# State-space stage with its decay in PSUM and more products on GpSimd; cross attention with folded query and key matrices

**Trace summary.** One profiled execution on the slowest core, in us unless ns is written; L12 is line 12 of the kernel. 1 busy time (PEld: TensorE's weight loads), 2 busy tenths in 40 slices (PEclk: granted clock), 3 DMA queues, 4 the chain that ended last, 5 costly groups with the idle time before them and its releaser, 6 DMA issues. The chain is left out here.

```text
span 3805.3 us, 48050 instructions
## 1 busy us (share of the span) xinstructions
PE 3331.1 (88%) x13206; PEld 1779.1 (47%) x13206; DVE 2103.4 (55%) x3459; ACT 2147.8 (56%) x4056; POOL 1113.1 (29%) x971
## 2 busy tenths in 40 slices
PE   3777787777999999998666999999999779999997
PEld 1222232224777777776222444444444444444443
DVE  3999999995666666665997333333434331111110
ACT  3566665664656565664555777777777442332332
POOL 2555544552222222211664333333333100000000
PEclk8888888888999999999987999999999989999999
DMA  3000000000000000000111000000000220000001
GB/s 163 9 17 17 17 14 17 11 14 17 16 20 15 20 15 20 15 18 22 42 44 46 10 12 17 12 17 12 15 14 12 78 94 14 22 17 19 22 17 58
DMA packets 63436, 99.94 MB, mean 26 GB/s; under 512 B 7168, under 2 KB 38032, under 8 KB 62864
## 3 DMA queue, kind: packets, MB, share of 16 engines
q1 hardware_dynamic: 63376, 99.23, 7.1%
HBM read 14.46 MB, written 4.19 MB: 5 GB/s over the span
## 5 line engine op out<-in xcount | busy, mean ns | idle before, releaser
L1274 POOL TENSOR_TENSOR d_pr<-d_pr,d_keep 128x512 f32<-128x512 f32 x256 | 320.1, 1271 | 567.0 <-ACT d_pr L1432 567.0
L235 PE MATMUL a_py<-a_prod,consts 128*128 128x512 f32 x512 | 342.9, 765 | 146.6 <-DVE a_prod L499 116.1
L217 POOL TENSOR_TENSOR a_bx<-a_bcopy,a_drive_u 128x512 f32<-128x512 f32 x256 | 347.6, 1361 | 355.3 <-ACT a_bcopy L406 314.5
L493 DVE TENSOR_TENSOR_SCAN a_state<-a_decay,a_bx 128x512 f32<-128x512 f32 x256 | 400.0, 1563 | 1.3 <-POOL a_bx L217 1.3
L688 POOL TENSOR_TENSOR b_pn<-b_e,b_inv 128x308 f32<-128x308 f32 x256 | 178.9, 699 | 695.8 <-DVE b_inv L852 694.0
L406 ACT ACTIVATE a_bcopy<-a_pb 128x512 f32<-128x512 f32 x256 | 151.0, 590 | 218.5 <-PE a_pb L249 203.8
L795 ACT ACTIVATE b_e<-b_e 128x308 f32<-128x308 f32 x256 | 117.7, 460 | 218.4 <-DVE b_e L861 218.2
L1827 PE MATMUL f_ph<-f_hb,wb 128*128 128x512 f32 x512 | 232.9, 599 | 6.3 <-ACT f_hb L1862 6.3
L235 PEld LDWEIGHTS a_py<-a_prod,consts 128*128 128x128 f32 x512 | 108.9, 235 | 266.4 <-DVE a_prod L499 184.6
L1827 PE MATMUL f_ph<-f_ha,wb 128*128 128x512 f32 x512 | 230.2, 598 | 2.3 <-DVE f_ha L1891 2.3
L1496 DVE TENSOR_SCALAR d_ln<-d_pn 128x512 f32<-128x512 f32 (+1 forms) x160 | 101.8, 636 | 197.8 <-PE d_pn L1327 197.8
(11 more groups left out here) (275 smaller groups left out, 7275.2 us busy)
## 6 DMA issues: line engine op xcount, KB each, us to landing
wb<-in_wb SPq DMA_DIRECT2D x1, 6714.0 KB, 33.6
x<-in_x SPq DMA_DIRECT2D x1, 4096.0 KB
a_xf<-x SPq DMA_DIRECT2D x16, 256.0 KB, 2.3
a_xt<-x SPq DMA_DIRECT2D x16, 256.0 KB, 2.3
x<-a_xo SPq DMA_DIRECT2D x16, 256.0 KB, 2.3
b_xf<-x SPq DMA_DIRECT2D x32, 128.0 KB, 2.0
b_xt<-x SPq DMA_DIRECT2D x32, 128.0 KB, 2.0
x<-b_xo SPq DMA_DIRECT2D x32, 128.0 KB, 2.0
```

The source lines that it names most:

```text
L217: gp.tensor_tensor(bx[:, k % 4, :], bcopy[:, k % 4, :], drive_u[:, p, :], ALU.mult).then_inc(*bxt.step("bx"))
L235: mm(py[:], S["ident"][:], prod[:, j % 4, :], start=j == 0, stop=j == SLOTS - 1).then_inc(*pey.step("y"))
L493: V.tensor_tensor_scan(state[:, j % 2, :], decay[:, j % 4, :], bx[:, j % 4, :], 0.0, ALU.mult, ALU.add).then_inc(*vs.step("scan"))
L1274: gp.tensor_tensor(half, half, keep[:].unsqueeze(1).to_broadcast([128, QP, SEQ]), ALU.mult).then_inc(*gmt.step(f"m{odd}"))
```

**Old kernel.**

| what | value |
|---|---|
| median of 3 runs | 3807.19 us (3804.27 to 3807.99) |
| the profiled execution | 3807.05 us, span 3805.3 us |
| state space, 100 to 900 us: busy PE / DVE / ACT / POOL | 604.76 / 738.61 / 485.13 / 407.15 us, PE clock 0.83 |
| cross attention, 1000 to 1700 us: busy PE / DVE / ACT / POOL | 700.00 / 459.87 / 435.72 / 143.98 us, PE clock 1.00 |
| DVE norm L432, cz L445, silu L451 (each once a group) | 683, 1022, 683 ns |
| DVE gate L454, delta L463, gated L471 (each once a group) | 1734, 2088, 1204 ns |
| DVE prod L499 (SBUF times PSUM), 256 times | 687 ns |
| ACT decay L409, bcopy L406, 256 times each | 710, 590 ns |
| POOL bx L217, 256 times; drive_u L221 | 1361 ns; 2182 ns |
| load of 256 KB (a_xf), issue to landing | 2.3 us |
| cross: DVE max L857, sub L861, sum L849, attn L843, qt L868 | 479, 479, 463, 425, 680 ns |
| cross: ACT kt L804, exp L795, pt L821; POOL pn L688 | 381, 460, 586; 699 ns |

**Task.**

```python
# L0_attn (state space), STATES N = 16
h = _norm(x, (1, 2)) @ w_in.T + b_in
h0 = h
hc = conv_general_dilated(h^T, conv_w, (1,), [(1, 1)]) + conv_b
h = silu(_norm(hc, (2,)))^T
A = exp(A_log)
Bm = h @ w_B.T + b_B
Cm = h @ w_C.T + b_C
Delta = softplus((h @ w_d1.T + b_d1) @ w_d2.T + b_d2)
A_bar = exp(-Delta[..., None] * A)
BX = (Delta * h)[..., None] * Bm[:, :, None, :]
_, states = associative_scan(comb, (A_bar, BX), axis=1)
y = einsum('blfn,bln->blf', states, Cm) + D * h
out = _norm(y * silu(h0), (2,)) @ w_out.T + b_out + x0

# L0_xattn (16 heads of 64, 77 keys)
Q = (X @ Wq.T + bq).reshape(b, lq, h, d)
K, V = split((encoder_out @ Wkv.T + bkv).reshape(b, lk, h, 2 * d))
weights = softmax(einsum('bqhd,bkhd->bhqk', Q, K) / 8)
out = einsum('bhqk,bkhd->bqhd', weights, V).reshape(b, lq, h * d) @ Wo.T + bo
```

**Patch.** State space: the decay is written by ScalarE to two PSUM banks, in place of four SBUF buffers. Row k of B goes to DRAM once a group and comes back by DMA, broadcast to 128 partitions, in place of a matmul and a copy. Five products and sums of the front and tail move from VectorE to GpSimd; the first normalisation is taken into the scale of the activation behind the projection. Every front step stands two slots earlier (LEAD). Cross attention: Wk^T Wq is made once for each head, with the query's bias and the centring in it, so that a group has one projection of the keys for each head (16 x 154 columns) and none of the queries; the scores are taken against x + 1. A unit is 8 heads instead of 4, and the residual is added by VectorE. The phase that folds matrices at the start of cross attention grows accordingly.

```diff
-        decay = sb("decay", [128, 4, N])
+        brow = sb("brow", [STATES, 2, N])
...
-        pb = [ps("pb0"), ps("pb1")]
+        decay = [ps("decay0"), ps("decay1")]
...
+        def lead(stage, g, p, k, front):
+
+            if k < SLOTS - LEAD:
+                if front:
+                    stage(k + LEAD, g + 1, 1 - p)
+            elif not isinstance(g, int) or g + 2 < G:
+                stage(k + LEAD - SLOTS, g + 2, p)
+
...
+                def spread_row(g, p, k, first):
+
+                    if not first:
+                        sp.wait_ge(*bxt.at("bx", SLOTS * g + k - 4))
+                    sp.dma_start(bcopy[:, k % 4, :], S["rows"][p, k:k + 1, :].to_broadcast([128, N])
+                                 ).then_inc(spread[k % 4], 16)
+
...
+                        if front and k == 12:
+                            sp.wait_ge(*sf.at("row", g + 1))
+                            sp.dma_start(S["rows"][q], brow[:, q, :]).then_inc(stored_b, 16)
...
+                        if front and k >= 13:
+                            if k == 13:
+                                sp.wait_ge(stored_b, 16 * g + 32)
+                            spread_row(g + 1, q, k - 13, not begun(g))
...
+                def front_pool(k, g, q):
+                    if k == 10:
+                        pool.wait_ge(*sf.at("crstd", g))
+                        gp.tensor_tensor(b4(zc[:]), b4(f1[:]), over(small[:, 7, :]), ALU.mult).then_inc(*gf.step("cz"))
+                    if k == 11:
+                        pool.wait_ge(*sf.at("sg1", g))
+                        gp.tensor_tensor(hs[:, q, :], zc[:], f1[:], ALU.mult).then_inc(*gf.step("silu"))
+                    if k == 12:
+                        pool.wait_ge(*sf.at("sg2", g))
+                        gp.tensor_tensor(b4(gate[:, q, :]), h0, b4(sig[:]), ALU.mult).then_inc(*gf.step("gate"))
+                    if k == 13:
+                        pool.wait_ge(*sf.at("hi", g))
+                        gp.tensor_tensor(bcf[:], bcf[:], bc3[:, q, :], ALU.subtract).then_inc(*gf.step("r1"))
+                    if k == 14:
+                        pool.wait_ge(*sf.at("mid", g))
+                        gp.tensor_tensor(bc3[0:32, q, :], bcf[0:32, :], bc3[0:32, q, :],
+                                         ALU.subtract).then_inc(*gf.step("lo"))
+                        pool.wait_ge(*vf.at("relu", g))
+                        gp.tensor_tensor(delta[:, q, :], f2[:], f3[:], ALU.add).then_inc(*gf.step("delta"))
+                    if k == 15:
+                        pool.wait_ge(*gf.at("delta", g))
+                        gp.tensor_tensor(drive_u[:, q, :], delta[:, q, :], hs[:, q, :],
+                                         ALU.mult).then_inc(*gf.step("u"))
 
                 def step(g, p, front, main, tail):
...
-                            pool.wait_ge(*copy_t.at("b", r))
+                            pool.wait_ge(spread[k % 4], 16 * (4 * g + k // 4 + 1))
                             if begun(r - 4):
                                 pool.wait_ge(*vs.at("scan", r - 4))
                             gp.tensor_tensor(bx[:, k % 4, :], bcopy[:, k % 4, :], drive_u[:, p, :],
                                              ALU.mult).then_inc(*bxt.step("bx"))
...
+                        if tail and k == 4:
+                            pool.wait_ge(*vt.at("y", g - 1))
+                            gp.tensor_tensor(t1[:], t1[:], gate[:, q, :], ALU.mult).then_inc(*gt.step("gated"))
...
-                            mm(pb[k % 2][:], S["sel"][:, k, :], bc3[:, p, :], start=True, stop=True
-                               ).then_inc(*peb.step("b"))
...
+                        for b in range(NB):
+                            op = A(h0[:, b, :], b4(pf[:])[:, b, :], ACT.Identity, scale=small[:, 3, b:b + 1],
+                                   bias=W["b_in"])
+                        op.then_inc(*sf.step("h"))
...
+                        A(brow[:, q, :], pv[0:STATES, :], ACT.Identity, bias=W["b_bc"][0:STATES, :]
+                          ).then_inc(*sf.step("row"))
...
-                            d = decay[:, k % 4, :]
-                            act.wait_ge(*peb.at("b", r))
-                            if begun(r - 4):
-                                act.wait_ge(*bxt.at("bx", r - 4))
-                            A(bcopy[:, k % 4, :], pb[k % 2][:], ACT.Copy).then_inc(*copy_t.step("b"))
-                            if begun(r - 4):
-                                act.wait_ge(*vs.at("scan", r - 4))
-                            A(b4(d)[:, :, 1:SEQ], b4(delta[:, p, :])[:, :, 1:SEQ], ACT.Exp,
+                                act.wait_ge(*gf.at("delta", g))
+                            if begun(r - 2):
+                                act.wait_ge(*vs.at("scan", r - 2))
+                            elif k < 2:
+                                act.wait_ge(*dzero.at(f"decay{k}", 0))
+                            A(b4(decay[k % 2][:])[:, :, 1:SEQ], b4(delta[:, p, :])[:, :, 1:SEQ], ACT.Exp,
                               scale=S["neg_a"][:, k:k + 1]).then_inc(*exp_t.step("decay"))
...
-                            V.tensor_tensor_scan(state[:, j % 2, :], decay[:, j % 4, :], bx[:, j % 4, :],
+                            V.tensor_tensor_scan(state[:, j % 2, :], decay[j % 2][:], bx[:, j % 4, :],
                                                  0.0, ALU.mult, ALU.add).then_inc(*vs.step("scan"))
...
+                wk3, wq3 = W["wk"], W["wq"]
+                for odd, held in ((0, pat), (1, pwo)):
+                    half = slice(64 * odd, 64 * odd + 64)
+                    pe.wait_ge(*vmade.at("wo1" if odd else "r", 0))
+                    for j in range(PAIRS):
+                        op = mm(held[j // 4][:, 128 * (j % 4):128 * (j % 4 + 1)], wk3[half, 128 * j:128 * (j + 1)],
+                                wq3[half, 128 * j:128 * (j + 1)], start=True, stop=True)
+                    op.then_inc(*made.step(f"at{odd}"))
...
+                V.tensor_tensor(rows[:], W["bq"], rows[:], ALU.subtract).then_inc(*vmade.step("rshift"))
+                dve.wait_ge(*vmade.at("rshift", 0))
+                V.tensor_scalar(rows[:], rows[:], 1.0 / C, None, ALU.mult).then_inc(*vmade.step("rmean"))
+                dve.wait_ge(*vmade.at("rmean", 0))
+                wq = W["wq"].rearrange("p (j c) -> p j c", j=PAIRS)
+                V.tensor_tensor(wq, wq, rows[:].unsqueeze(2).to_broadcast([128, PAIRS, C]), ALU.add
+                                ).then_inc(*vmade.step("r"))
                 dve.wait_ge(*made.at("ao", 0))
...
-        pscore = [ps("pscore0"), ps("pscore1")]
+        pscore = ps("pscore", 1024)
         ptr = [ps("ptr0"), ps("ptr1")]
         pattn = ps("pattn")
-        pproj = [ps("pproj0"), ps("pproj1")]
+        py = ps("py")
+        pv = ps("pv")
         pout = ps("pout")
 
         load = ctx.enter_context(nc.semaphore("b_load"))
...
+                            gp.tensor_tensor(xs[:, q, :], xf[:, q, :], ones[:], ALU.add).then_inc(*xst.step("x"))
...
+                def weighted(gu, pu, j, r):
+                    b = j // 2
+                    pe.wait_ge(*pcopy.at("p", r))
+                    if j == 0:
+                        pe.wait_ge(*vcopy.at("v", SLOTS * gu + SLOTS - 1))
+                    if begun(r - 1):
+                        pe.wait_ge(*vatt.at("attn", r - 1))
+                    for h in range(2 * QH):
+                        half, pair = 64 * (h % 2), h // 2
+                        head = 2 * QH * (j % 2) + h
+                        op = mm(pattn[half:half + 64, SEQ * pair:SEQ * (pair + 1)],
+                                vv[:, pu, b, DH * head:DH * (head + 1)],
+                                pt_sb[:, h // QH, SEQ * (h % QH):SEQ * (h % QH + 1)], start=True, stop=True,
+                                skip_group_check=True)
+                    op.then_inc(*pea.step("a"))
+
+                def scores(gu, pu, j, r):
+                    b = j // 2
+                    if j == 0:
+                        pe.wait_ge(*ycopy.at("y", YP * gu + YP - 1))
+                    if begun(r - 1):
+                        pe.wait_ge(*vmax.at("sub", r - 1))
+                    for i in range(2):
+                        c = 2 * (j % 2) + i
+                        op = mm(pscore[:, 512 * i:512 * i + UW], xs[:, pu, SEQ * b:SEQ * (b + 1)],
+                                yy[:, pu, b, QH * c:QH * (c + 1), :].rearrange("p h k -> p (h k)"), start=True, stop=True)
+                    op.then_inc(*pes.step("s"))
+
+                def keys(g, q, i):
+                    r = YP * g + i
+                    if begun(r - 1):
+                        pe.wait_ge(*ycopy.at("y", r - 1))
+                    for h in range(2):
+                        op = mm(py[:, NC * h:NC * (h + 1)], W["at"][:, 128 * (2 * i + h):128 * (2 * i + h + 1)], cf[:, q, :],
+                                start=True, stop=True)
+                    op.then_inc(*pey.step("y"))
+
+                def turned(gu, pu, j, r):
```

(126 more changed lines are left out.)

375 lines of the change are left out of this document (135 added, 240 removed).

**Outcome.** Faster: a run takes 2.7% less time than it did.

The changed kernel takes 3707.05 us (3702.01 to 3707.74), the kernel before 3807.59 us beside it: a ratio of 0.9729 (0.9718 to 0.9741), 100.5 us less. The forecast was 3591 us, range 3515 to 3680; the direction was right and the gain less than half of it.

What follows compares the result with a forecast made beforehand. The prediction took VectorE to bound the state space and TensorE cross attention. From 3807 us it took 154 for the state space and 70 for cross attention and added 8 for folding: 3591 us, range 3515 to 3680.

Steps and rivals of the forecast that it cites:

- the state-space group before the change: State-space stage, kernel before: 152 scans in 500 us taken as 52.6 us a group, VectorE busy for almost all of it.
- the idle time left to VectorE in that stage: State space: 6 us of stalls added a group, for two decay buffers and in-order ScalarE and GpSimd, giving 43 us.
- TensorE's wait in cross attention: Cross attention: 0.5 us a group lost to single PSUM buffers and VectorE waiting for the exponential, leaving 2.2 x 32 = 70 us.
- Scan of 1.1 to 1.2 us with the decay in PSUM: State-space scan on VectorE: one SBUF source left, so 1.1 to 1.2 us instead of 1.57, 6.5 us a group.
- GpSimd at 31 and ScalarE at 29 us, neither a bound: State-space group after the change: ScalarE has about 29 us of work and GpSimd about 31, neither a bound.
- VectorE's work down from 50.6 to about 37 us a group: State space: shorter scans save 6.5 us a group and six VectorE operations going away 7.4 us.
- The broadcast by DMA in time: State space: the DMA broadcast, 256 KB and about 2.3 us to land, has three slots of lead.
- Cross attention, TensorE's work down from 27.0 us a group by 2.7: 32 groups bound by TensorE: score, query and key pairs and centred residual out, eight key pairs and eight 308-column scores in.
- Folding at 8 us: Folding the matrices for cross attention costs about 8 us once.
- The way to slower: State space: two decay buffers and row broadcasts tie slots to ScalarE or DMA round trips; 57 us a group, 3815 us; slower 0.05.

**Why the prediction had the direction right and the size wrong.**

The main cause of the outcome is that the scan and GpSimd's products no longer exclude each other, and that GpSimd can then carry five more of VectorE's operations. In the kernel before the scan had both sources in SBUF: 149 of its 256 scans began beside a running GpSimd product and took 1813 ns on average, the other 107 took 1213. With the decay in PSUM both kinds take 1214, which is 89 us less inside the scans. When only the place of the two decay buffers was set back to SBUF, the time rose from 3707.1 to 3843.4 us, above the kernel before. With the decay in PSUM, moving five products to GpSimd is worth 65 us: with them back on VectorE the kernel took 3772.6 us. In the traces the state-space stage gave 93 of 105 us; cross attention and its folding alone gave 9 (3800.3 us against 3809.3).

The Trainium skill, page "SBUF — State Buffer", section "Who interferes with whom", says that a VectorE instruction with two SBUF inputs contends with a GpSimd instruction that reads SBUF, and that one with at most one SBUF input, outside the 2-port modes, does not. The traces agree on both: 1831 ns a scan with the decay in SBUF, 1208 to 1224 with it in PSUM.

The gain fell short of the forecast by three terms of its sum: the state-space group before the change (forecast 52.6 us, measured 50.6), the idle time left to VectorE in that stage (forecast 6 us a group, measured 9.2 in its middle and about 8 over all groups), and TensorE's wait in cross attention (forecast 0.5 us a group, measured 1.7). Point by point:

- Scan of 1.1 to 1.2 us with the decay in PSUM: right, 1.21. GpSimd at 31 and ScalarE at 29 us, neither a bound: 29.3 and 26.2 measured (382.37 and 342.17 of 600 us).
- VectorE's work down from 50.6 to about 37 us a group, by the shorter scan and six operations fewer: the end is right, 36.7, by the luck of two errors. The work before was 48.5, and it fell by 11.8 and not 13.9: the scans gave 5.6 us a group and not 6.5, and the clip of h0 became 1.0 us longer.
- A group of 52.6 us before, counted from 152 scans in 500 us: wrong, and it is 32 us of the overshoot. The stretch from 400 to 900 us ran past the last scan at 876 us. From first to last scan the group was 50.6 us, and 16 x 2.0 us were never there to be gained.
- Six us of stalls a state-space group, from two decay buffers in place of four and from ScalarE and GpSimd working in order: too small. The pace over all groups was 44.6 us, not 43: 26 us. The two decay buffers cost nothing (VectorE had no idle time ahead of a scan from 300 to 750 us), and for ScalarE it waited 2.3 us a group, ahead of the relu. The largest wait, 6.2 us a group, was for the broadcast of C on TensorE, which stood in order behind other waits: 3.3 us a group for the silu product of GpSimd, with a granted clock of 0.50 behind it, and 3.4 for a sum of VectorE's own.
- What a change of that order is worth was measured, its path only in part. With the projection behind the silu product, and all that follows it, one slot later the kernel took 3677.7 us, 29.4 less. The wait ahead of the relu fell to 0.5 us a group, while the one for the broadcast of C stayed at 5.9. What the 5.9 us cost stays open.
- The broadcast by DMA in time: right. It took 3.3 us to land rather than 2.3, and GpSimd's waits name the scan, the front's operations and never this load.
- Cross attention, TensorE's work down from 27.0 us a group by 2.7: nearly, to 24.6. Half a us of stalls, for single PSUM buffers and for VectorE waiting for the exponential, was the wrong term: it was 1.7, all at the head of a slot, where TensorE waits in order for ScalarE's copy of the turned weights. With the weighted sums moved behind the scores, and VectorE's addition of the value bias behind its subtraction, the group took 24.8 us and the kernel 3659.3, 47.7 less. In the sum the group at 26.3 instead of 24.8 us is 48 us in 32 groups, 38 of them the wait (1.2 us a group more than forecast) and the rest TensorE's work (24.6 us and not 24.3). The rest of the 52 us between 70 and 17.5 is a group before of 26.9 and not 27.0 us, and the ends of the stage.
- Folding at 8 us: right, 8.0.
- The way to slower, a state-space group tied to round trips of ScalarE or the DMA: it did not come about. The waits in program order took part of the gain in both stages and never all of it.

The forecast gain was 216 us and the one between the two traces 105. Of the 111 us between them, 32 and 26 in the state space and 52 in cross attention are accounted for.

**What to carry to other kernels.**

When VectorE and GpSimd both run products out of SBUF, look for instructions whose longest time is about the other engine's time longer than their shortest; one source put into PSUM can free both engines, and here that comes before moving work to GpSimd: with the products moved and the decay in SBUF the kernel took 3843.4 us, more than the 3807.6 before. When the work of a bound engine is cut, forecast the waits in program order anew for each slot: here TensorE, with less to do, stood waiting where it had been covered, and a change of order alone gave back 29 us in one stage and 48 in the other. When such a change pays, look whether the wait that it was meant for became shorter: for the 29 us it hardly did, and another one had. Count a stage's pace from its first to its last instruction and not over a window that may run past its end.

**What was not expected of the hardware.**

A tensor_scalar of VectorE (SBUF to SBUF, 128x512 float32, the clip of h0) took 1427 ns on average in the kernel after, where it took 413 ns in the kernel before:

```profile
L448 DVE TENSOR_SCALAR a_f<-a_hpad 128x512 f32<-128x512 f32 x8 | 3.3, 413 | 0.0
```

In the order of the kernel after it begins beside a GpSimd product 15 of 16 times; the one time that it does not, it took 417 ns. One of the 15:

```profile
404.24 1.27 POOL L262 TENSOR_TENSOR a_bx<-a_bcopy,a_drive_u 128x512 f32<-128x512 f32 x1
...
404.36 1.43 DVE L500 TENSOR_SCALAR a_f<-a_hpad 128x512 f32<-128x512 f32 x1
```

It ends 0.28 us after the product does. With the five products back on VectorE it took 414 ns again. So the conflict also touches this operation with a single source, for about 1 us a group. The Trainium skill, page "SBUF — State Buffer", section "Who interferes with whom", says that a tensor_scalar can enter a 2-port mode and in it contends with GpSimd; the wait in these rows agrees, and the mode itself no row shows.

The wait of VectorE against GpSimd can pile up: with the decay in SBUF the longest of 256 scans took 6669 ns, where the kernel before had 2301 as its longest. In 15 of 16 groups one scan waited through five GpSimd products that followed one another without a gap, took about 6.5 us and ended 1.08 us after the last of them. Why the waiting scan did not get its turn between two of them was not tried.

With the broadcast of rows from DRAM the DMA moved 109 GB/s from 100 to 700 us (15 before), with VectorE and ScalarE at their usual durations beside it: the product from PSUM stayed at 687 ns, the activation at 630. Other transfers of 256 KB became longer, the load of a_xf from 2.3 to 3.8 us and the store of a_xo from 2.3 to 3.7, while the load of a_xt stayed at 2.3.
